# Another order of the work between the token features and the first scans of a one-layer tower

### Which function is being tuned?

```python
def attn(x):                                        # x = layernorm(h), weights left out of the arguments
    xx, z = split(x @ W_in.T);  z = silu(z)
    xx = silu(einsum('ed,bld->bel', conv_w, xx) + conv_b[None, :, None])
    xs = stack([xx, flip(xx, axis=-1)], axis=1)     # K = 2 directions
    dts, Bs, Cs = split(einsum('bkdl,kcd->bkcl', xs, x_proj_w), [R, R + N], axis=2)
    delta = softplus(einsum('bkrl,kdr->bkdl', dts, dt_w) + dt_b[None, :, :, None])
    def step(h, (dt, ut, bt, ct)):                  # scanned over the tokens
        h = exp(dt[..., None] * A) * h + (dt * ut)[..., None] * bt[:, :, None, :]
        return h, einsum('bkdn,bkn->bkd', h, ct)
    y = scan(step) + Dvec * xs
    y = layernorm(y[:, 0] + flip(y[:, 1])) * z
    return y @ W_out.T
h = tok(x, mask)                                    # 4 features of a token times a 64-wide projection
h = h + attn(layernorm(h))
h = h + ffn(layernorm(h))                           # shared + routed expert, two layers
```

### What was edited?

The order of the work changes on all five queues between the features and the first scans; what is computed stays the same.

- GpSimd starts to split the raw features when VectorE has split the normalized ones (`part_step` 5), not as soon as the features are there.
- TensorE turns the normalized parts first and mixes the projections of `u` with them; `b_t(0)` follows `u`; the raw parts are turned between the projections of `z`, into banks 0 and 2. `c_rows(0)`, `dt(1)`, `b_t(1)` and `c_rows(1)` now come ahead of `du_t(0)`, and the first three bursts follow one another. `b_t(1)` and `c_rows(1)` have PSUM banks of their own for that.
- VectorE copies all four raw banks (ScalarE copied two before), builds the first segment's diagonals between these copies, and does the small work on biases and routes behind `clamped(1)`.
- ScalarE does the first `decay` ahead of the copies of the bursts, and the copies of later bursts stand one step later.
- The sums of expert weights are made in a tile of their own (`wes`) and not in the room of the C rows; their store follows the first three loads of C rows.

```diff
--- before.py
+++ after.py
@@ -83,8 +83,8 @@
 def copies(s):
 
     if s == 0:
-        at = {(0, 2): (0, 0, 0, 0), (0, 3): (2, 2, 2, 2), (1, 0): (4, 4, 5, 5), (1, 1): (7, 7, 8, 8),
-              (1, 2): (10, 10, 11, 11), (1, 3): (14, 14, 15, 15)}
+        at = {(0, 2): (1, 1, 2, 2), (0, 3): (3, 3, 4, 4), (1, 0): (5, 5, 6, 6), (1, 1): (8, 8, 9, 9),
+              (1, 2): (11, 11, 12, 12), (1, 3): (14, 14, 15, 15)}
     elif s + 1 < NSEG:
         at = {(s + 1, i): (4 * i + 2, 4 * i + 2, 4 * i + 3, 4 * i + 3) for i in range(4)}
     else:
@@ -173,6 +173,10 @@
         carry = sb("carry", [DI, N])
 
 
+        wes = sb("wes", [HID, NX * NL * HID])
+        wall = wes[:].rearrange("p (x l j) -> p x l j", x=NX, l=NL)
+
+
         NBIG = 2 * N * HC + NPV * 2 * HC + NCR * CN * HC
         big = sb("big", [128, NBIG])
         hb = big[:, 0:2 * N * HC].rearrange("p (r n t) -> p r n t", r=2, n=N)
@@ -189,7 +193,6 @@
         pp = big[0:NSK, 12688:12768].bitcast(BF16).rearrange("p (b c v) -> p b c v", b=B, v=5)
         rem = big[:, 12768:12864].rearrange("p (v c) -> p v c", v=3)
         prs = big[0:NSK, 12864:12928].rearrange("p (v b c) -> p v b c", v=2, b=B)
-        wall = big[:, 19456:23552].rearrange("p (x l j) -> p x l j", x=NX, l=NL)
         parts = big[:, 10448:11600].bitcast(BF16).rearrange("p (v c i j f) -> p v c i j f", v=2, c=NC, i=3, j=3)
         outer = big[:, 11600:12112].rearrange("p (f c) -> p f c", c=NC)
         outg = big[:, 12112:12624].rearrange("p (f c) -> p f c", c=NC)
@@ -204,7 +207,6 @@
 
         sq, rs, tt, hn, fa, fb = (hb[:, 0, 3 + 2 * w:5 + 2 * w, :] for w in range(6))
         fc = hb[:, 0, 0:2, :]
-        wes = sb("wes", [HID, 2 * GQ * NL * HID])
         we = wes[:].rearrange("p (r l j) -> p r l j", r=2 * GQ, l=NL)
 
 
@@ -229,8 +231,8 @@
         feat, ss_ready, rstd_ready = (sem(n) for n in ("features", "ss_ready", "rstd_ready"))
         eps_set = sem("eps_set")
         part_step, fts_ready, fts_copied = (sem(n) for n in ("part_step", "parts_t", "parts_t_copied"))
-        raw_step, raw_ready, raw_copied, raw_copied_v = (sem(n) for n in (
-            "raw_part_step", "raw_parts_t", "raw_parts_copied", "raw_parts_copied_vector"))
+        raw_step, raw_ready, raw_copied_v = (sem(n) for n in (
+            "raw_part_step", "raw_parts_t", "raw_parts_copied"))
         xz_ready, xz_done = sem("xz_ready"), sem("xz_done")
 
         x_ready, x_min, x_exp, x_ln, x_delta, x_du = (sem(n) for n in (
@@ -259,7 +261,7 @@
 
         W2, WDT = slice(0, FR), slice(FR, FR + K * DI)
         turn_bank = (3, 4, 6, 0)
-        raw_banks = (4, 5, 0, 3)
+        raw_banks = (0, 2, 0, 2)
         GX, GRAM = slice(WDT.stop, WDT.stop + FR), slice(WDT.stop + FR, WDT.stop + FR + NF * NF)
 
         def con(name, rows=128):
@@ -346,7 +348,8 @@
 
         YB, AB, PB, SB_ = 0, 1, 1 + NA, 7
         dt_bank = [AB, AB + 1] + [SB_] * (NSEG - 2)
-        c_bank = [YB] + [SB_] * (NSEG - 1)
+        c_bank = [YB] * 2 + [SB_] * (NSEG - 2)
+        bt_bank = [PB] + [SB_] * (NSEG - 1)
         dut_bank = [PB, YB] + [PB] * (NSEG - 2)
         bank_in, bank_var, bank_h1, bank_ffn = (0, 7), (1, 2), (3, 4), (5, 6)
         early_var, early_h1 = (3, 4), (5, 6)
@@ -378,13 +381,6 @@
                 sp.dma_start(dst[:], src).then_inc(s_late, 16)
             sp.dma_start(wall, wr.rearrange("x i l j -> i x l j")).then_inc(s_wall, 16)
 
-            sp.wait_ge(si_ready, 1)
-            sp.wait_ge(wall_summed, 8)
-            sp.dma_start(wsum[0:NX].rearrange("x i l j -> i x l j"), wall).then_inc(wsum_stored, 16)
-            sp.dma_start(wsum[NX], si[:]).then_inc(wsum_stored, 16)
-
-            sp.wait_ge(route_step, 5)
-            sp.wait_ge(wsum_stored, 32)
             for s in range(NSEG):
                 _, k, q = segment(s)
                 if k == 0:
@@ -397,7 +393,15 @@
                     src = crow[q, k * N + i * CN:k * N + (i + 1) * CN, :].rearrange("n t -> (n t)")
                     sp.dma_start(cr[:, blk % NCR].rearrange("p n t -> p (n t)"), src.partition_broadcast(128)
                                  ).then_inc(c_loaded[blk % NCR], 16)
+                    if blk == NCR - 1:
+                        sp.wait_ge(si_ready, 1)
+                        sp.wait_ge(wall_summed, 8)
+                        sp.dma_start(wsum[0:NX].rearrange("x i l j -> i x l j"), wall).then_inc(wsum_stored, 16)
+                        sp.dma_start(wsum[NX], si[:]).then_inc(wsum_stored, 16)
                     if NSEG // 2 <= s < NSEG // 2 + 2 * GQ // CB_:
+                        if i == 0:
+                            sp.wait_ge(route_step, 5)
+                            sp.wait_ge(wsum_stored, 32)
                         e = blk - NSEG // 2 * CB_
                         expert(sp, e // GQ, e // GQ, e % GQ, we_first[e // GQ])
 
@@ -418,8 +422,8 @@
         @block.gpsimd
         def _(pool):
             pool.wait_ge(feat, 10)
+            pool.wait_ge(part_step, 5)
             in_parts(pool, 0, raw_step, 0)
-            pool.wait_ge(part_step, 5)
             pool.wait_ge(si_ready, 1)
             pool.wait_ge(s_wall, 16)
             for i in range(8):
@@ -496,11 +500,6 @@
             act.wait_ge(g_step, 1)
             act.activation(gwh[:, 1, :], gwr[:], ACT.Copy).then_inc(g_half, 1)
             act.preload_act_table_set("silu_and_others")
-            for i in range(2):
-                act.wait_ge(raw_ready, i + 1)
-                act.activation(f36[:, i * 1024:(i + 1) * 1024], ps[0:FR, raw_banks[i], :].bitcast(BF16), ACT.Copy
-                               ).then_inc(raw_copied, 1)
-
             for w, (dst, bias) in enumerate(((u, chn("conv_b")), (z, 0.0))):
                 for i in range(Q):
                     act.wait_ge(xz_ready, w * Q + i + 1)
@@ -601,16 +600,15 @@
                         act.activation(fa[:, q, :], ps[:, early_var[q], :], ACT.Relu, bias=chn("bi")).then_inc(q_f0, 1)
 
             softplus(0)
+            act.wait_ge(neg_a, 1)
+            act.wait_ge(eps_set, 1)
+            decay(0)
             copy_dut(0)
             softplus(1)
-            act.wait_ge(neg_a, 1)
-            act.wait_ge(eps_set, 1)
-            for g in (0, 2):
-                copy_b(0, 0, g)
-            decay(0)
-            for g in (0, 2):
-                copy_b(0, 1, g)
             copy_c(1)
+            for i in range(2):
+                for g in (0, 2):
+                    copy_b(0, i, g)
 
             for s in range(NSEG):
                 for n in range(N):
@@ -855,34 +853,6 @@
                 dve.tensor_copy(f36[:, i * 1024:(i + 1) * 1024], ps[0:FR, raw_banks[i], :].bitcast(BF16)
                                 ).then_inc(raw_copied_v, 1)
 
-            clamped(0)
-            copy_raw(2)
-            copy_raw(3)
-            dve.tensor_copy(brh[:], br[:]).then_inc(bias_step, 1)
...
-            dve.tensor_scalar(slot[:], rtw[:, 3, :], float(NX), None, ALU.add).then_inc(route_step, 1)
-
-
             def delta(s):
 
                 k = segment(s)[1]
@@ -895,7 +865,7 @@
 
                 dve.wait_ge(bt_ready, s + 1)
                 opt_ge(dve, b_ready, 4 * (4 * (s - 1) + 3 + i // 2), s > 0)
-                dve.tensor_tensor(bd[:, i], ps[:, SB_, i * N:(i + 1) * N].unsqueeze(2).to_broadcast([128, N, PG]),
+                dve.tensor_tensor(bd[:, i], ps[:, bt_bank[s], i * N:(i + 1) * N].unsqueeze(2).to_broadcast([128, N, PG]),
                                   con("id32").unsqueeze(1).to_broadcast([128, N, PG]), ALU.mult).then_inc(d_built, 1)
 
             def copy_b0(i, g):
@@ -939,17 +909,46 @@
                         dve.tensor_tensor(hn[E:128, q, :], ps[E:128, early_h1[q], :], rs[E:128, q, :], ALU.mult
                                           ).then_inc(q_hn, 1)
 
+            clamped(0)
+            for i in range(2):
+                copy_raw(i)
             for i in range(TB):
                 diagonal(0, i)
+            for i in range(2, 4):
+                copy_raw(i)
             delta(0)
             dve.wait_ge(x_delta, 1)
             dve.tensor_tensor(du[:, 0, :], dl[:, 0, :], u[:, tokens(0)], ALU.mult).then_inc(x_du, 1)
             clamped(1)
-            for g in (1, 3):
-                copy_b0(0, g)
-            for g in (1, 3):
-                copy_b0(1, g)
+
+            dve.tensor_copy(brh[:], br[:]).then_inc(bias_step, 1)
...
+            dve.tensor_scalar(slot[:], rtw[:, 3, :], float(NX), None, ALU.add).then_inc(route_step, 1)
+
             delta(1)
+            for i in range(2):
+                for g in (1, 3):
+                    copy_b0(i, g)
 
             for s in range(NSEG):
                 for n in range(N):
@@ -1083,22 +1082,24 @@
             def raw_t(i):
 
                 opt_ge(pe, raw_step, 4, i == 0)
-                opt_ge(pe, fts_copied, (0, 0, 1, 4)[i], i > 1)
+                pe.wait_ge(fts_copied, raw_banks[i] + 1)
+                opt_ge(pe, raw_copied_v, i - 1, i > 1)
                 parts_t(0, i, raw_banks[i], raw_ready)
 
```

(105 more changed lines are left out.)

### Where does the old version spend its time?

The page is one execution under the profiler, slowest core; times in us unless marked ns, Lnnn a source line. Parts: engine busy times, 40 slices in busy tenths (PEclk is TensorE's granted clock), DMA queues, the critical chain, the costliest instruction groups (busy, mean ns, idle before and its releaser), DMA issues.

```text
span 518.7 us, 7222 instructions
## 1 busy us (share of the span) xinstructions
PE 465.8 (90%) x2386; PEld 238.6 (46%) x2386; DVE 426.6 (82%) x485; ACT 395.5 (76%) x719; POOL 347.1 (67%) x184
## 2 busy tenths in 40 slices
PE   4693889998999999898999999998999989999996
PEld 3542444354444444343544444443544433557555
DVE  7997587999999999999999999999999999422321
ACT  3475587879898898978797979889798987455651
POOL 0352267778888979788787878888988986331230
PEclk9995579999999999999999999999999999999999
DMA  8405624444644454444646555544446451043451
GB/s 260 153 1 177 243 87 162 168 166 166 236 158 174 173 216 180 162 164 167 214 177 239 172 214 187 204 201 195 162 162 229 178 185 58 2 138 93 136 158 46
DMA packets 24145, 85.08 MB, mean 164 GB/s; under 512 B 3629, under 2 KB 13998, under 8 KB 15662
## 3 DMA queue, kind: packets, MB, share of 16 engines
q1 hardware_dynamic: 22082, 81.24, 43.3%
q0 software_dynamic: 1152, 3.15, 2.2%
q10 hardware_dynamic: 876, 0.24, 0.2%
HBM read 80.82 MB, written 3.80 MB: 163 GB/s over the span
## 4 chain that ended last, share of the span: by engine, by line
PE 35%; ACT 28%; DVE 24%; issue 8%; POOL 2%; DMA 2%; POOLq 1%; SPq 0%; DVEq 0%
DVE big L922 13%; PE ps L1209 13%; ACT big L542 11%; ACT ps L558 10%; PE ps L1188 5%; PE ps L1281 5%; DVE bd L898 4%; PE ps L1168 3%; PE ps L1154 2%; ACT dut L532 2%; DVE big L738 2%; ACT xe L519 2%; ACT xe L517 1%; POOL big L444 1%; PE ps L1115 1%
## 5 line engine op out<-in xcount | busy, mean ns | idle before, releaser
L444 POOL TENSOR_TENSOR big<-big 128x1024 f32<-128x1024 f32 x128 | 300.8, 2364 | 58.9 <-DVE big L922 56.5
L922 DVE TENSOR_TENSOR_SCAN big<-ps,carry,big 128x512 f32<-128x512 f32 x192 | 237.1, 1269 | 10.0 <-ACT ps L558 9.1
L1209 PE MATMUL ps<-big,cf 128*128 128x512 f32 x512 | 240.6, 603 | 1.2 <-POOL big L444 1.2
L558 ACT ACTIVATE ps<-dl,na 128x512 f32<-128x512 f32 x256 | 176.1, 694 | 23.9 <-DVE big L922 23.2
L542 ACT ACTIVATE big<-ps 128x512 f32<-128x512 f32 x252 | 135.0, 591 | 23.1 <-PE ps L1188 23.1
L1209 PEld LDWEIGHTS ps<-big,cf 128*128 128x128 f32 x512 | 91.7, 190 | 109.7 <-issue 99.8
L1188 PE MATMUL ps<-bd,dut 32*128 32x256 f32 x1024 | 78.0, 421 | 24.9 <-ACT big L542 21.6
L1188 PEld LDWEIGHTS ps<-bd,dut 32*128 32x128 f32 x1024 | 48.9, 194 | 75.6 <-ACT big L542 45.4
L922 DVE TENSOR_TENSOR_SCAN big<-ps,big 128x512 f32<-128x512 f32 x64 | 75.8, 1212 | 6.8 <-ACT ps L558 6.5
L898 DVE TENSOR_TENSOR bd<-ps,cf 128x512 f32<-128x512 f32 x64 | 42.6, 669 | 5.3 <-PE ps L1188 4.1
L320 POOL DMA_DIRECT2D wes<-wsum x24 | 13.0, 543 | 45.2 <-issue 43.8
(11 more groups left out here) (180 smaller groups left out, 348.9 us busy)
## 6 DMA issues: line engine op xcount, KB each, us to landing
big<-crow SPq DMA_DIRECT2D x64, 1024.0 KB, 4.7
wes<-wsum SPq DMA_DIRECT2D x40, 128.0 KB, 3.0
wes<-wsum POOLq DMA_DIRECT2D x24, 128.0 KB, 2.8
big<-tokrow SPq DMA_DIRECT2D x2, 1024.0 KB, 6.8
big<-wr SPq DMA_DIRECT2D x1, 2048.0 KB, 11.7
wsum<-big SPq DMA_DIRECT2D x1, 2048.0 KB, 7.6
h_t<-z SPq DMA_DIRECT2D x8, 128.0 KB, 2.9
crow<-cst SPq DMA_DIRECT2D x8, 64.0 KB, 4.3
```

Of the source, the lines that this page charges most:

```text
L444: pool.tensor_tensor(pv[:, at % NPV], hb[:, s % 2, 2 * j:2 * j + 2, :], cr[:, blk % NCR, n:n + 2, :], ALU.mult).then_inc(p_done, 1)
L558: act.activation(ps[:, AB + st % NA, :], dl[:, s % 3, :], ACT.Exp, scale=na[:, k * N + n:k * N + n + 1]).then_inc(a_ready, 1)
L922: dve.tensor_tensor_scan(h, way(ps[:, AB + st % NA, :]), h, initial, ALU.mult, ALU.add).then_inc(scan_done, 1)
L1209: pe.matmul(ps[:, YB, :], con("cen128"), pv[:, at % NPV, w, :], start=False, stop=stop).then_inc(sum_done, 1)
```

### How fast was the old version?

| | before |
|---|---|
| time, median of 3 | 525.87 us (518.93 to 525.95) |
| the profiled execution: time, span | 520.37 us, 518.7 us |
| PE (TensorE matmul) | 465.8 us busy, 90% |
| DVE (VectorE) | 426.6 us busy, 82% |
| ACT (ScalarE) | 395.5 us busy, 76% |
| POOL (GpSimd) | 347.1 us busy, 67% |
| chain that ended last | PE 35%, ACT 28%, DVE 24%, issue 8% |
| granted TensorE clock by 40 slices, in tenths | 9995579999999999999999999999999999999999 |

### What did the forecast say?

Bound by a chain hopping between VectorE, ScalarE and TensorE until the first scans, then by nearly full VectorE. Savings summed to 1 to 4 us, perhaps up to 5 more from an earlier clock rise: 519.5 us, range 512 to 524.

### What happened to the run time?

Change in run time: +1.1%.

| | before | after |
|---|---|---|
| time, median | 520.67 us (517.97 to 528.38) | 527.08 us (523.25 to 532.45) |
| profiled execution: time, span | 520.37 us, 518.7 us | 527.60 us, 525.9 us |
| PE, DVE, ACT, POOL busy | 465.8, 426.6, 395.5, 347.1 us | 472.4, 422.7, 394.6, 346.0 us |

The ratio is 1.0108, 95% interval 1.0086 to 1.0130: the kernel became slower by about 1.1%, inside 2%.

What follows compares the result with a forecast made beforehand.

Steps and rivals of the forecast that it cites:

- The split of the normalized parts without GpSimd beside it gains 1.5 us: Before the products: one 128x128 scaling and two 128x512 operations lose about 1.5 us to GpSimd overlap; projections start that much sooner.
- The first softplus ends near 43.5 us: Up to the first gain: the logarithm ends near 43.5 us, diagonals (2.39 us) already built, first gain about 2 us sooner.
- Of the third burst's 5 us the later copies give back half, and the fifth burst is 1 us sooner: Up to the fourth scan: third burst some 5 us sooner, copies behind decays return half; scans 2.5, fifth burst 1 us sooner.
- From there 1 to 4 us remain, 3 likeliest: From the fifth burst on: TensorE works without a break, so 1 to 4 us of saving remain, 3 likeliest.
- The time is 519.5 us, between the ends of three times before: Whole kernel: three earlier times spread over 7 us; a place between their ends, 519.5 us, range 512 to 524.
- a danger to the first segment: Strongest way to slower: TensorE's clock stays lower some 12 us longer into the first segment, costing about 6 us, making 529.

### Why was the prediction wrong?

The kernel became slower, 527.08 us against 520.67. In the traced executions two losses of 5.6 and 4.4 us stand against gains of 4.1. The larger, the main cause and the one that the prediction did not have, is TensorE's lower rate ahead of the first scan: 5.6 us. In what follows a turn is one of TensorE's transposes of the feature parts, and a burst is one of the groups of matmuls that spread gain times B for the scans. The ledger is read at the second segment's first scan, 89.31 us before and 95.18 after, since the distance of 5.9 us made there stays for the next thirteen segments.

1. *The split of the normalized parts without GpSimd beside it gains 1.5 us.* The step holds, a little smaller. The scaling of 128x128 fell from 0.77 to 0.29 us; of the two operations of 128x512 one fell from 1.21 to 0.69, the other took 0.69 in both. The first turn of normalized parts starts at 25.89 and not at 27.08 us: 1.2 us gained, 0.1 of it there before the split. The Trainium skill, "SBUF — State Buffer", section "Who interferes with whom", says that a product with both inputs in SBUF contends with GpSimd's reads; these rows agree.

2. *The first softplus ends near 43.5 us.* This is the step that failed. It lies within 0.4 us of the kernel before, and so takes for granted the rate that turns and projections had there from 30 us on (eight turns 0.62 us). After the change TensorE turned eight in 1.04 us from 28 to 45 us, was busy all the time, and the softplus ended at 50.14 us. With idle TensorE time ahead of the turns filled by matmuls that nothing reads, and the order as changed, sixteen turns took 1.07 us and not 1.89 in the profiled execution, the softplus ended at 44.15, and from the first turn of normalized parts to the first scan it took 29.10 us, not 34.66 (29.26 in the kernel before). So the rate cost 5.6 us, and with the higher rate the forecast of the time line is good to within a microsecond. The cross-check has one order of the front at either rate: with all turns of normalized parts in one piece ahead of the projections it took 28.36 us from first turn to first scan in one trace and 34.26 in another. The kernel before reaches the higher rate near 30 us by itself; with fourteen such matmuls there the same distance was 28.86 us and not 29.26, and its time did not measurably move (ratio 1.0017, 0.9982 to 1.0053).

3. *Of the third burst's 5 us the later copies give back half, and the fifth burst is 1 us sooner.* At the higher rate these numbers came true: with turns in one piece the third burst starts at 53.73, the fourth at 60.15, the fifth at 66.03 us (58.76, 63.03 and 67.22 before): 5.0, 2.9 and 1.2 us sooner. The reason was that ScalarE's copies stand behind exponentials that wait for scans. That is so ahead of the fifth burst (a wait of 0.97 us); ahead of the fourth the copies stand behind the copy of the second segment's turned gain, which waits 1.18 us for TensorE. What the prediction missed is that this is a price which only the steps ask: with the old steps alone put back the whole change took 521.91 us and not 527.08, and the first segment 30.19 us and not 34.63; the late steps alone made the kernel before take 525.35 us against 520.16 (ratio 1.0135, 1.0087 to 1.0183), and its first segment 37.45 us and not 32.97. In the traces they cost 4.4 to 4.5 us in either kernel.

4. *From there 1 to 4 us remain, 3 likeliest.* Too much even at the higher rate: the second segment then starts at 88.69 us (turns in one piece), 0.6 sooner than before. The rest of the new order does gain: with the steps as before, the first segment is 2.8 us shorter (32.97 to 30.19 us, first scan to first scan). The second segment's products no longer stand between two bursts, and the third burst starts with the first scan (60.10 and 60.14 us), no longer 2.4 us behind it.

5. *The time is 519.5 us, between the ends of three times before.* The three had a median of 525.87 us, while 520.67 is the median of many more. From there 3 us off would have been 517.7. Twelve executions with turns in one piece and old steps had four of 515.0 to 515.9 us and a median of 521.84: the gain is in the order, when the rate allows it.

The sum: 5.56 for the rate and 4.44 for the steps, less 1.19 for the earlier turns, 2.78 for the rest of the first segment and 0.16 for the order of the front, is 5.87 us.

The lower rate stood in the prediction only as a danger to the first segment, behind 72 us; the same danger ahead of the first scan was not asked for, though the change breaks up just the run of turns behind which the clock rose before. That this danger was put at 529 us, near the measured time, is luck: in the first segment the rate rose no later than the segment itself came (the first burst at the higher rate starts at 79.67 us, 5.9 later than before). Why the rate stays low ahead of the first scan is open. Gaps among the turns do not explain it: in one execution TensorE worked without a gap from 26.5 us and the rate rose only at about 49; in another with the same order it rose at 29. How often each kernel meets the lower rate is not shown either: the changed order of the front without added matmuls was traced twice, both times at the lower rate, and none of the changed kernel's 32 timed executions took less than 523.25 us.

### What carries over to other kernels?

Ahead of a reordering on TensorE, ask of each stretch at which of its two rates its durations were measured, and what the engine did ahead of it; a sum by durations holds only if the new order keeps that. Copies that release the next burst belong right behind the burst on the copying engine: behind operations with waits of their own (here a copy that waits for TensorE, and exponentials that wait for scans) they pass those waits on to the bursts. Changes of order that come in one edit are worth timing one by one: here one table of steps took back more than the rest gained.

### What did the runs show of the hardware?

- TensorE stayed at its lower rate through 22 us without a gap (26.5 to 48.9 us, bf16 turns and projections over 36 partitions, then fp32 products), and in another execution of the same front order it rose at 29 us. The Trainium skill, "TensorE: Matmul & The Clock Gate", section "What's actually happening", says that the activity window runs freely, so that the moment of the rise depends on where in it a kernel's first matmul falls, and shifts by some 500 ns. The two executions differ by 20 us, which that does not account for, and no run here shows the window.
- The rate can fall while TensorE works: with matmuls added ahead of the turns it fell at 33 us (eight turns 0.62 us before, 1.04 after), in a stretch without a gap from 27 to 45 us. Why is open.
- The granted clock in a trace can be wrong at its beginning: 1.00 from 31 to 40 us in one trace and 0.50 in another, with the same instructions of the same duration (1.04 us for eight turns). The same page, section "Seeing it yourself", warns that clock records are not reliable; these two traces agree. Durations of known instructions are the better clock.
- VectorE's 96x256 operations on the biases took 1.38 us beside GpSimd's additions before, and 0.48 us where GpSimd was idle after the change. No run changes the overlap alone.
